# A block-diagonal product on TensorE in two row halves instead of one full-height matmul

### Which function is being tuned?

```python
x0 = xk = e                                   # [1024 samples, 39 fields, 16]
for W in (f0, f1, f2):                        # [39*39,128], [128*39,128], [128*39,128]
    z = einsum('bfd,bgd->bfgd', x0, xk).reshape(b, f * g, d)
    xk = einsum('bpd,pm->bmd', z, W)
    outs.append(xk)
z = sum(concatenate(outs, axis=1), axis=-1)   # [1024, 384]
h = relu(concatenate([z, dense_ctx], 1) @ W_top1 + b_top1)
h = relu(h @ W_top2 + b_top2)
y = h @ W_top3
```

### What does the change do?

`x2T` of a unit is cut into rows 0 to 63 and 64 to 127, samples 0 to 3 and 4 to 7 of the unit. Each half is multiplied with its own 64 rows of a diagonal that is now only 4 samples (160 columns) wide; the upper half's result goes to `p_cross`, the lower half's to `p_top`. Two units are done in one go, two matmuls each, so there are 4 matmuls and 2 copies for a pair of units (before: 2 and 2). ACT makes 4 copies a group for the diagonal, where it made 8. The places of the product among the blocks change, and those of one group's diagonal.

```diff
-    CONTRACT_AT = ((2, 8, 14, 20), (56, 62, 68, 74), (82, 88, 94, 100), (122, 128, 134, 140))
+    CONTRACT_AT = ((8, 20), (74, 79), (90, 100), (128, 140))
+    JH, PH = J // 2, P // 2        # 4 samples, 64 rows
+    PAIR = 2
-    DIAG_AT = ((22, 25, 28, 31), (75, 76, 77, 79), (101, 102, 104, 105), (142, 144, 147, 149))
+    DIAG_AT = ((22, 25, 28, 31), (81, 82, 84, 86), (101, 102, 104, 105), (142, 144, 147, 149))
-        own_sample = sb("own_sample", [P, J])
+        own_sample = sb("own_sample", [P, JH])
-        x0_diag = sb("x0_diag", [P, UG, J, FB])
+        x0_diag = sb("x0_diag", [P, UG, JH, FB])
...
-            dve.reduce_sum(own_sample[:], ident[:].rearrange("p (j d) -> p j d", d=D), AX.X).then_inc(setup_done, 1)
+            dve.reduce_sum(own_sample[:], ident[:].rearrange("p (h j d) -> p j h d", j=JH, d=D), AX.XY).then_inc(setup_done, 1)
...
-                for j in range(J // 4 * part, J // 4 * (part + 1)):
+                for j in range(JH // 4 * part, JH // 4 * (part + 1)):
                     act.activation(x0_diag[:, :, j, :], x0R[:, UG * g:UG * (g + 1), :], ACT.Copy,
                                    scale=own_sample[:, j:j + 1]).then_inc(diag_ready, 1)
...
-            def cross_out(c, g, units):
-                for u in units:
-                    act.wait_ge(cross_summed, value(UG * group(c, g) + u + 1))
-                    at = J * (UG * g + u)
-                    act.activation(cross[:, :, at:at + J],
-                                   p_cross[:, 0:J * FB].rearrange("p (j f) -> p f j", f=FB),
-                                   ACT.Copy).then_inc(cross_ready, 1)
+            def cross_out(c, g, pairs):
+                for pair in pairs:
+                    act.wait_ge(cross_summed, value(UG // PAIR * group(c, g) + pair + 1))
+                    at = J * (UG * g + PAIR * pair)
+                    for half, bank in enumerate((p_cross, p_top)):
+                        act.activation(cross[:, :, at:at + PAIR * J].rearrange("p f (u h j) -> p h f u j", h=2, j=JH)[:, half],
+                                       bank[:, 0:PAIR * JH * FB].rearrange("p (u j f) -> p f u j", u=PAIR, f=FB),
+                                       ACT.Copy).then_inc(cross_ready, 1)
...
-            def contract(c, g, units):
-                for u in units:
-                    n = unit(c, g, u)
-                    if u == 0:
-                        pe.wait_ge(diag_ready, value(J * (group(c, g) + 1)))
-                    pe.wait_ge(joined, value(JOINS * (n + 1)))
-                    wait(pe, cross_ready, n)
-                    pe.matmul(p_cross[:, 0:J * FB], x2T[:, g % 2, u, :],
-                              x0_diag[:, u, :, :].rearrange("p j f -> p (j f)"),
-                              start=True, stop=True).then_inc(cross_summed, 1)
+            def contract(c, g, pairs):
+                for pair in pairs:
+                    n = unit(c, g, PAIR * pair)
+                    if pair == 0:
+                        pe.wait_ge(diag_ready, value(JH * (group(c, g) + 1)))
+                        pe.wait_ge(top_evac, value(top_use(c, 0)))
+                    pe.wait_ge(joined, value(JOINS * (n + PAIR)))
+                    wait(pe, cross_ready, n)
+                    for i in range(PAIR):
+                        u = PAIR * pair + i
+                        for half, bank in enumerate((p_cross, p_top)):
+                            rows = slice(PH * half, PH * (half + 1))
+                            last = pe.matmul(bank[:, JH * FB * i:JH * FB * (i + 1)], x2T[rows, g % 2, u, :],
+                                             x0_diag[rows, u, :, :].rearrange("p j f -> p (j f)"),
+                                             start=True, stop=True)
+                    last.then_inc(cross_summed, 1)
```

More of the change, by code:

```diff
@@ L349, in load_x0R @@
                 sums, scales, diags = (0, 0, 0) if first else (
-                    worked_out(sp, each * done) for each in (SUMS * UG, ACTS * UG, J))
+                    worked_out(sp, each * done) for each in (SUMS * UG, ACTS * UG, JH))
                 base = value(c * (P * D * F) + h * (U // HALVES * J * D * F))
@@ L441, in join @@
                 pool.wait_ge(joined, value(JOINS * n + 4))
-                wait(pool, cross_summed, UG * (group(c, g) - 1))
+                wait(pool, cross_summed, UG // PAIR * (group(c, g) - 1))
                 pool.tensor_tensor(x2T[:, g % 2, u, :], blocks[:, 1, 0, :], blocks[:, 1, 1, :],
@@ L732, in body @@
                         rows_out(c, t - COPY_LAG)
-                        if t in DIAG_AT[g]:
-                            diag(c, g, DIAG_AT[g].index(t))
+                        for of in range(GRP):
+                            if t in DIAG_AT[of]:
+                                diag(c, of, DIAG_AT[of].index(t))
                 if not (isinstance(c, int) and c == 0):
@@ L739, in end @@
             def end():
-                cross_out(LASTC, GRP - 1, range(UG))
+                cross_out(LASTC, GRP - 1, range(UG // PAIR))
                 r3_out(LASTC)
@@ L880, in end @@
             def end():
-                contract(LASTC, GRP - 1, range(UG))
+                contract(LASTC, GRP - 1, range(UG // PAIR))
                 layer3(LASTC, range(F))
```

### What did one profiled run look like?

One profiled execution on the slowest core, in us unless ns is written; L12 is line 12 of the kernel. 1 busy time (PEld: TensorE's weight loads), 2 busy tenths in 40 slices (PEclk: granted clock), 3 DMA queues, 4 the chain that ended last, 5 costly groups with the idle time before them and its releaser, 6 DMA issues.

```text
span 1382.4 us, 25724 instructions
## 1 busy us (share of the span) xinstructions
PE 1272.5 (92%) x5816; PEld 1003.2 (73%) x5816; DVE 1180.9 (85%) x3485; ACT 861.1 (62%) x2765; POOL 1057.9 (77%) x958
## 2 busy tenths in 40 slices
PE   0088999999999999999999999999999999999997
PEld 0056677787768877787777877788777877788786
DVE  1278999978998899988999789988999799988981
ACT  1146677657765587657766577665875577665772
POOL 7368888886888868887788878888688876654571
PEclk9998999999999999999999999999999999999998
DMA  9541242113221132113212142111321231211000
GB/s 252 139 103 38 56 93 57 59 32 83 54 57 58 51 67 62 55 42 67 76 57 59 30 86 62 44 58 52 82 64 38 59 66 61 61 50 51 6 1 0
DMA packets 135638, 86.03 MB, mean 62 GB/s; under 512 B 107750, under 2 KB 116304, under 8 KB 135434
## 3 DMA queue, kind: packets, MB, share of 16 engines
q1 hardware_dynamic: 124360, 79.66, 21.0%
q0 software_dynamic: 9984, 2.58, 2.0%
q10 hardware_dynamic: 1168, 2.56, 0.5%
HBM read 77.09 MB, written 10.79 MB: 64 GB/s over the span
## 4 chain that ended last, share of the span: by engine, by line
PE 60%; DVE 13%; POOL 10%; issue 9%; ACT 4%; SPq 1%; DMA 1%; DVEq 1%; POOLq 0%; ACTq 0%
PE p_y L854 14%; PE p_y L856 13%; PE p_y L855 13%; DVE sum_y L557 10%; POOL emb L417 6%; PE p_top L771 5%; PE p_cross L760 3%; PE p_x L832 3%; PE p_x L833 3%; PE p_x L834 3%; ACT scaled_y L632 2%; DVE prod L508 2%; POOL scaled_y L431 1%; POOL scaled_y L435 1%; PE p_top L795 1%
## 5 line engine op out<-in xcount | busy, mean ns | idle before, releaser
L632 ACT ACTIVATE scaled_y<-p_y,x0R 128x128 f32<-128x128 f32 x2048 | 583.0, 377 | 235.0 <-PE p_y L856 189.8
L557 DVE SCALAR_TENSOR_TENSOR sum_y<-p_y,x0R,sum_y 128x128 f32<-128x128 f32 x2432 | 670.5, 338 | 50.9 <-PE p_y L856 50.0
L854 PE MATMUL p_y<-w_high,x_high 128*128 128x512 f32 (+1 forms) x1280 | 552.6, 432 | 32.8 <-DVE sum_y L557 19.7
L856 PE MATMUL p_y<-w_high,x_low 128*128 128x512 f32 (+1 forms) x1280 | 498.5, 389 | 0.0
L855 PE MATMUL p_y<-w_low,x_high 128*128 128x512 f32 (+1 forms) x1280 | 498.4, 389 | 0.0
L417 POOL DMA_INDIRECT emb<-in_tbl,ids_sb x312 | 327.6, 1050 | 112.4 <-issue 71.6
L854 PEld LDWEIGHTS p_y<-w_high,x_high 128*128 128x128 f32 x1280 | 241.4, 189 | 143.7 <-DVE sum_y L557 74.8
L856 PEld LDWEIGHTS p_y<-w_high,x_low 128*128 128x128 f32 x1280 | 241.0, 188 | 52.1
L855 PEld LDWEIGHTS p_y<-w_low,x_high 128*128 128x128 f32 x1280 | 242.6, 190 | 44.4
L610 ACT ACTIVATE prod_high<-prod 117x512 fp32r<-117x512 f32 x224 | 143.5, 640 | 209.9 <-DVE prod L508 204.8
L435 POOL TENSOR_TENSOR scaled_y<-scaled_y,sum_y 128x512 f32<-128x512 f32 x128 | 194.8, 1522 | 43.9 <-DVE sum_y L557 35.6
(11 more groups left out here) (50 smaller groups left out, 720.6 us busy)
## 6 DMA issues: line engine op xcount, KB each, us to landing
pair_b<-x_twice SPq DMA_DIRECT2D x64, 702.0 KB
pair_a<-x_twice SPq DMA_DIRECT2D x32, 234.0 KB
pair_b<-x_twice SPq DMA_DIRECT2D x32, 234.0 KB
emb<-in_tbl,ids_sb POOLq DMA_INDIRECT x312
x_twice<-emb SPq DMA_DIRECT2D x64, 78.0 KB, 3.7
x_rows<-emb_df ACTq DMA_DIRECT2D x8, 312.0 KB, 3.3
x0R<-x_rows SPq DMA_DIRECT2D x16, 156.0 KB, 5.6
f_fg<-in_L_rec_f SPq DMA_DIRECT2D x2, 760.5 KB
```

The source lines that it names most:

```text
L557: dve.scalar_tensor_tensor(sum_y[:, u % 2, i, :], p_y[k % YBANKS][:, i * P:(i + 1) * P], x0R[:, UG * g + u, f:f + 1], scaled_y[:, u % 2, 0 ...
L632: last = act.activation(scaled_y[:, u % 2, a, i, :], p_y[k % YBANKS][:, i * P:(i + 1) * P], ACT.Copy, scale=x0R[:, UG * g + u, BF * b + i: ...
L854: pe.matmul(bank, x1_high[:, g % 2, columns], high, start=True, stop=False)
L856: pe.matmul(bank, x1_low[:, g % 2, columns], high, start=False, stop=True).then_inc(y_ready, 1)
```

### What were the times without the change?

| what | value |
|---|---|
| median of 3 runs | 1380.43 us (1376.57 to 1381.34) |
| profiled execution, its own time | 1384.25 us |
| its span | 1382.4 us |
| busy share: PE, DVE, ACT, POOL | 92%, 85%, 62%, 77% |
| PE busy from 470 to 630 us of the span | 156.60 of 160 us, granted clock 1.00 |
| DVE, ACT, POOL busy in the same stretch | 144.82, 106.00, 132.23 us |
| product matmuls L760 | 91.3 us busy, 128 matmuls in two passes each, 438 ns a pass |
| copies of the product L650 | 58.6 us busy, 128 of 458 ns |
| chain that ended last, by engine | PE 60%, DVE 13%, POOL 10%, issue 9%, ACT 4% |

### Did it help?

Run time stayed within half a per cent, up by 0.45%.

The changed kernel took 1389.48 us (median of 6 runs, 1385.92 to 1390.45) where the kernel before took 1380.88 us (6 runs, 1376.57 to 1385.22). The ratio is 1.0045, 95% interval 1.0029 to 1.0062: slower by almost half a per cent. In the profiles the span went from 1382.4 to 1387.7 us.

A forecast was written before the change was run, and what follows sets the result against it. The prediction took TensorE as the limit where the change acts. From 1380 us it took 6 us for the pairs' product and 3 us for shorter waits for ACT's scaling, giving 1371 us, range 1350 to 1392.

The forecast's parts named there:

- The price of the product: TensorE's product for a pair of units: 0.67 us plus 0.3 us charged, against 1.07 us before; net gain 0.1 us.
- passes that partly overlap: In a pair's product, one half's second pass runs beside the other's first: five steps, 0.67 us, a gain of 0.4 us.
- the change of the matmul's height: Around a pair on TensorE: 0.4 us lost around the 16-row matmul of L785, of which 0.3 us a pair was charged.
- 0.1 us for each of the 64 pairs: Net gain on TensorE from the pairs' product, counted in full over 64 pairs: 6 us.
- TensorE's busy share over a whole chunk: Where the change acts, 470 to 630 us, TensorE is the limit: busy 156.60 of 160 us.
- The slower side: Chance 0.28 for a slower kernel; strongest way: each pair pays 0.4 us for the change of height, 1406 us.
- halves that don't overlap: In each pair's product the row halves run one after the other: 26 us more over 64 pairs, 1406 us.

### Why was the prediction wrong?

The forecast was 1371 us, faster, with a range of 1350 to 1392 us; 1389.48 us lies inside it, on the other side of the kernel before.

**The price of the product was right, in part by luck.** The forecast gave a pair of units 0.67 us for passes that partly overlap and charged 0.3 us for the change of the matmul's height, 0.97 us in place of 1.07. The trace has 0.94 us, from two misses that cancel: the passes overlap fully (four steps, 0.54 us), and what is put down to the change of height costs 0.4 us. A kernel with full-height matmuls in the same pairs at the same blocks took 1397.1 us, and the halves there 1388.4 us, so the halves, with the shorter diagonal, are worth about 9 us.

**The failing step was to count 0.1 us for each of the 64 pairs as if TensorE set the pace everywhere, and to give the new places no price at all.** That step rested on TensorE's busy share over a whole chunk, 156.6 of 160 us. But the chunk has two limits. From block 20 to block 80 TensorE sets the pace: in the chunk before the last it is busy 67.63 of 67.63 us and VectorE 58.11. From block 80 on VectorE does: it is busy 35.43 of 35.91 us (blocks 80 to 119) and 34.62 of 35.22 us (blocks 120 to 159). TensorE's time counts in full in the first and hardly at all in the second: in the kernel with the pairs moved behind block 80, blocks 80 to 119 held four pairs (3.8 us) in place of the four single products before the change (2.1 us), and took 36.12 us after 35.91.

**The main cause of the slower time is the new places: of the pairs between blocks 74 and 100, and of the diagonals that go with them.** With two pairs moved from 74 and 79 to 82 and 86, the next two diagonals and the pairs at 90 and 100 moved back accordingly, and the halves kept, the kernel took 1368.2 us: 1.1% faster than before the change (ratio 0.9891, 0.9872 to 0.9910), some 21 us below the changed kernel. With the pairs left at 74 and 79 and full-height matmuls it was 1.1% slower than before (1.0113). The traces show two things:

- TensorE's stretch gains nothing. In blocks 20 to 80 stood five single products of 0.54 us, now three pairs of 0.94 us, since the change moved a sixth unit there: 2.7 against 2.8 us. The stretch took 67.63 us before and 67.66 after. With the pairs of 74 and 79 moved out it took 65.88 us, less by nearly all of their 1.88 us.
- The rest of the chunk, up to the next one's block 20, became longer, 93.9 us in place of 92.7 in the mean of six chunks. The pair at 79 stands right ahead of the place where VectorE's stretch begins. There VectorE stands still 0.89 us for TensorE and then 0.82 us for ACT, which has two copies of the product, the new diagonal and a copy of embedding rows to make; before the change it stood still 0.48 us. Blocks 80 to 119 went from 35.91 to 36.59 us. That the waits are what made them longer is read from the trace of one chunk and was not isolated.

So the 21 us are not the size of the harm, which is 8.6 us: 12.4 of them are TensorE's stretch made shorter than it ever was, and at most the rest is a loss taken back.

In VectorE's stretches the 0.13 us a pair, and the places that were freed, turn into waits for VectorE, up to 0.6 us each, that the kernel before did not have.

**The slower side had been seen for the wrong reason.** The forecast named halves that don't overlap, for 1406 us. They do overlap.

**Other causes tried.** TensorE stands still 2.7 us at three of the four jumps back of its loop, while blocks of its instructions are fetched anew. With the loop written out those gaps were gone, and the kernel took 1391.9 us, no less. The wait for the diagonal at block 90 was removed by issuing that pair at block 94: 1388.4 us, no gain either. A part that was not isolated is the clock: TensorE's granted clock is 1.00 throughout chunks 1 to 6 of the kernel before, and 0.93 to 0.96 at the start of four of these chunks in the changed kernel. With the loop written out it fell in two, whose first 40 blocks took 1.9 us longer than those of the undisturbed ones, 3.8 us in all. The kernel with the moved pairs has such falls in three chunks and is the fastest all the same.

What stays open: how much belongs to the pair at 74, to the one at 79, to the later places of the pairs at 90 and 100, and to the diagonal, which the change moved from blocks 75 to 79 into VectorE's stretch (81 to 86); all of them were moved together. How much of the 8.6 us goes with the clock is open too. Blocks 120 to 159 became 0.65 us longer in the chunk before the last, but not in chunks 2 and 5 (35.6 us before and after). Single units at the later places were not tried.

### What carries over to other kernels?

When one engine is busy 98% of a chunk and another 93%, don't multiply a saving by its count: cut the chunk where the mix of work changes, read which engine fills each piece, and price each piece of work by the piece it stands in. A change that is forced to move work for another reason (here a bank that is free only after block 70) has two effects, and the move can be the larger one: here two choices of places differ by 21 us, and the halves with their shorter diagonal are worth some 9 us. Count before and after how many pieces stand in each engine's stretch: five single products against three pairs would have shown that TensorE's stretch gains nothing. Work of an engine goes where that engine has slack; that it should also stay away from the place where the other engine's busy stretch begins is likely from the waits seen here, but was not isolated.

### What did the runs show of the hardware?

**Row halves overlap pass by pass.** Matmuls of 64 rows on the two halves of the array, written to two banks, start within 0.01 us of each other, and both passes of each do so: eight passes of 0.135 us took four steps. The lower half's first pass does not wait for the upper half's second one, although the upper half's matmul comes first in the program. The Trainium skill, "TensorE: Matmul & The Clock Gate", Part 3, says that matmuls in distinct row groups run at the same time and start within about 4 ns; the trace agrees with the first and, at its resolution, with the second.

**Going from 128 rows to fewer and back cost 0.4 us**, in steps that are each 0.1 to 0.2 us too long: the same for a pair of units in 64 rows and for the single matmul of 16 rows in the first perceptron layer.

**A loop's instructions can stay loaded, or be fetched anew.** In the kernel before, the queue that loads TensorE's instructions moves 24 blocks of 16 KB and none from 381 to 1050 us, through the last four of the loop's five rounds (the trace has them some 10 us earlier than the 391 and 1061 us that were written down ahead of the run with the loop written out). That the queue is TensorE's shows when its loop alone is written out: then it moves 46, five or six more for each of those rounds. With 32 more matmul passes and 32 more weight loads a chunk it moves 52, the new ones in three of the loop's rounds, each of which begins with a gap of 2.7 us. The size of the program alone does not decide: the same loop with one pair four blocks later moved 43 blocks and had two such gaps. The Trainium skill, "Runtime: NRT & Kernel Launch", Instruction fetch mechanics, says that TensorE holds 128 KiB of instructions, refilled in 16 KiB blocks, and that a taken branch to a place outside of the current window of two pages forces a fetch before execution goes on. The blocks' size and the gaps agree with it; a window of two does not, since a body of five or six blocks came round four times without a fetch. No run here measured the limit.

**The granted clock fell after some standstills.** In the changed kernel three of the four falls come with the 2.7 us gaps at the jumps, which end at 401.73, 726.29 and 887.80 us: the granted clock is 0.74 from 400 to 405 us, 0.67 from 725 to 730, and 0.71 and 0.61 in the two stretches from 885 to 895. The fourth came after a wait of 1.93 us for VectorE that ended at 569.21 us; here are the stretches around it. Columns: stretch, length, busy time (and instructions) of PE, PEld, DVE, ACT, POOL, then granted clock, DMA share, GB/s.

```profile
560.00:565.00 5.00, 4.33 (x18) 3.02 (x17) 4.88 (x16) 1.59 (x6) 4.69 (x5) 1.00 0.02 5
565.00:570.00 5.00, 3.08 (x13) 1.94 (x11) 2.86 (x11) 2.91 (x10) 4.22 (x5) 0.97 0.23 40
570.00:575.00 5.00, 5.00 (x22) 3.48 (x21) 5.00 (x16) 3.25 (x11) 4.69 (x5) 0.69 0.17 48
```

For part of the last stretch TensorE ran at the lower of its two levels, 1.2 in place of 2.4 GHz. In the kernel before, the corresponding wait of 1.38 us (it ended at 565.77) was followed by no such fall. Not each standstill is: with the loop of the changed kernel written out, a wait of 1.94 us that ended at 405.77 us was not followed by one either (granted clock 1.00 from 400 to 415 us).
